# Order of the score, subtraction and P V matmuls in a fused attention and mixture-of-experts kernel

## The chip, the cores and the metric

The kernel runs on the 8 NeuronCores of one Trainium2 chip. Every core does the same program on its own 2 of the 16 batch rows, and no core talks to another. The metric is the device time of one execution in microseconds, that of the slowest core. The kernel before took 46.89 us, the median of 3 runs (46.66 to 46.99).

## The reference

For each of 16 batch rows, `x` is a matrix of 64 channels by 256 positions. Cut to what matters:

```python
x = x + xattn(layernorm(x), ctx)          # 16 batch rows, 2 on each core
x = x + ffn(layernorm(x))                 # 8 experts, top 2, and one shared expert

def xattn(mask, encodings):               # H = 8 heads of width 8, t = 256 positions
    q, k, v = split(mask.T @ w_in.T + b_in)
    scores = q @ k.T / sqrt(8)            # 256 x 256 for each batch row and head
    scores = where(abs(i - j) <= 64, scores, -big)
    o = softmax(scores) @ v
    o = relu((o @ w_out.T + b_out).T) * encodings
    return o.T @ w_ct + b_ct
```

The attention is a band of half width 64, so for each half of 128 queries (or keys) only 192 keys (or queries) count.

## The kernel before, in words

A core has 2 batch rows x 8 heads = 16 heads in all, worked on in `ROUNDS` = 4 rounds of `G` = 4 heads. Head g of a round lives on the 32 partitions of row group g, so that the four heads' matmuls use four separate quarters of TensorE's rows. `FIRST` is the pair of heads (0, 1), `SECOND` the pair (2, 3). All semaphore waits and the order of instructions on every engine are written out by hand.

A round r goes through these steps:

1. `score(r, g, qt)` (L509): the scores of head g, queries on the partitions, one f32 matmul of 192 columns for each half `qt`, into the bank `s_ps[g]`. The trace shows each f32 matmul as two records.
2. `maxima(r, g)` (L313, VectorE): adds the band and takes the row maximum of each half, then frees `s_ps[g]` through `max_done`. Behind the first half of head 0 of the next round stands `max_head(r)`, behind the second half `max_rest(r)`, which put the maxima of round r into `mparts` as two bf16 parts.
3. `turn_max(r)` (L557): eight small matmuls turn `mparts`, so that the maxima lie along a row; ScalarE copies them to `mrow` (L206), in the last round VectorE does (L359).
4. `score_t(r, g, kt)` (L515): the scores once more, keys on the partitions, into `t_bank(r, g)`. It needs the bank that the exponential of the round before read.
5. `less_max(r, pair)` (L567): subtracts the maxima by a matmul of `mrow` with -1 on top of the transposed scores; the last of its four matmuls, that of the pair's second head, tells ScalarE (`t_done`).
6. `exp` (L208, ScalarE): the exponential of a pair, 768 elements a partition, into `pt`. GpSimd cuts the band out of it (L270, L272); for the second pair of round 2 VectorE does it (`band_last`, L354), and in the last round TensorE adds the band ahead of the exponential (`band_t`, L540).
7. `outputs(j)` (L579): P times V of round j, eight f32 matmuls into a bank of its own. VectorE then transposes (L324), takes reciprocals of the sums (L328) and divides (L332): three instructions a round, here called a trio. `turn_back` (L339) ends it, and the product with `w_o` (L662) follows.

The order on TensorE in before: in round r's turn of the loop the scores of round r+1 for `FIRST` are issued together with the transposed scores of round r-1 for `SECOND` (`both`), then `less_max(r-1, SECOND)`; then the scores of round r+1 for `SECOND` with the transposed scores of round r for `FIRST`, ahead of which PE waits for the exponential of round r-1; then `turn_max(r)` and `less_max(r, FIRST)`. P V of round 0 stands behind the turn of round 2, P V of round 1 behind the turn of round 3, those of rounds 2 and 3 behind the last subtraction. `keep_warm` are matmuls on constants whose result nobody reads.

After attention come the layernorm, the experts and the output, L662 to L734, which the change does not touch.

## Time and profile before

| | |
|---|---|
| median of 3 runs | 46.89 us (46.66 to 46.99) |
| the profiled execution | 46.79 us, slowest core 44.8 us from first to last instruction |
| spans of the 8 cores | 43.9 to 44.8 us |
| PE busy on the slowest core | 38.7 us, 86% of the span |
| VectorE | 30.0 us, 67% |
| ScalarE | 16.4 us, 37% |
| GpSimd | 11.0 us, 25% |
| the rounds of attention | about 7 to 24 us of the span |

PE's busy share is not its load: the records of concurrent heads overlap, and their ends are modelled. In the rows below a time is a start, in microseconds from the first instruction of that core, so times of two cores can't be laid side by side, only differences. "PE" is TensorE, "DVE" VectorE, "ACT" ScalarE. In brackets stands how long the engine had been idle, and whom it waited for.

### The profile page before, as it was taken

What the parts mean: (1) busy time and instruction counts of PE and PEld (TensorE: products, weight loads), DVE (VectorE), ACT (ScalarE), POOL (GpSimd) and SP (SyncE); (2) the same over time, 40 slices, a digit from 0 to 9 for tenths busy, and PEclk for the clock granted to TensorE, in tenths of its full rate; (3) what the DMA queues carried; (4) which work ended last, traced back from release to release, by engine and by line L of the source; (5) the groups of instructions that cost most, each with busy time, mean ns of one, the idle gap of its engine ahead of it and who ended that gap; (6) DMA issues with size and microseconds to landing.
All of it is one profiled execution on the core that took longest, in us unless ns stands there. A gap on an engine that the chain in (4) does not pass through costs nothing.

```text
span 44.7 us, 1149 instructions; the slowest of 8 cores (43.9 to 44.8 us)
## 1 busy us (share of the span) xinstructions
PE 38.9 (87%) x417; PEld 28.0 (63%) x417; DVE 30.0 (67%) x153; ACT 16.4 (37%) x38; POOL 11.0 (25%) x30
## 2 busy tenths in 40 slices
PE   2998597999999599999998999799999999999500
PEld 1321184745577267654643977699999998998300
DVE  2006332599977969974976958508769989978920
ACT  2900019855168477377652000533241222201000
POOL 4900484500006959948000000230000000000000
PEclk9999999999999999999999999999999999999998
DMA  0294899999899988100000000000000000000012
GB/s 0 67 183 32 232 261 302 337 297 313 272 305 346 363 329 320 66 0 15 0 0 0 0 0 0 0 0 0 15 0 0 0 0 0 0 0 0 0 51 66
DMA packets 1444, 4.66 MB, mean 104 GB/s; under 512 B 160, under 2 KB 928, under 8 KB 1056
## 3 DMA queue, kind: packets, MB, share of 16 engines
q1 hardware_dynamic: 1296, 4.54, 35.2%
q10 hardware_dynamic: 144, 0.07, 0.5%
q8 instruction: 3, 0.05, 0.4%
q14 instruction: 1, 0.01, 0.0%
HBM read 4.47 MB, written 0.13 MB: 103 GB/s over the span
## 4 chain that ended last, share of the span: by engine, by line
PE 70%; DMA 6%; ACT 6%; DVE 5%; issue 4%; POOL 1%; DVEq 1%; ACTq 0%; POOLq 0%
PE s_ps L510 13%; PE s_ps L688 11%; PE t_ps L688 7%; DMA xin<-x 6%; PE t_ps L574 4%; PE t_ps L714 4%; PE t_ps L516 4%; PE s_ps L594 3%; PE t_ps L487 3%; PE s_ps L714 2%; DVE acc L425 2%; ACT pt L211 2%; PE t_ps L670 2%; PE t_ps L563 2%; PE t_ps L501 2%
## 5 line engine op out<-in xcount | busy, mean ns | idle before, releaser
L316 DVE CUSTOM_DVE_ANT_0 masked<-s_ps,masks 128x192 f32<-128x192 f32 x32 | 9.6, 351 | 2.4 <-PE s_ps L510 2.4
L487 PE MATMUL t_ps<-const-bfloat16-1.0 128*128 128x512 bf16 (+1 forms) x16 | 5.9, 473 | 1.3 <-PEq L797 0.8
L510 PE MATMUL s_ps<-k,qm 32*128 32x192 f32 x64 | 6.5, 343 | 0.5 <-ACT k L188 0.2
L211 ACT ACTIVATE pt<-t_ps 128x768 f32<-128x768 f32 x7 | 5.7, 811 | 2.4 <-PE t_ps L574 2.4
L516 PE MATMUL t_ps<-qm,k 32*128 32x192 f32 x56 | 6.4, 346 | 0.0
L510 PEld LDWEIGHTS s_ps<-k,qm 32*128 32x128 f32 x64 | 4.6, 184 | 2.0 <-issue 1.3
L270 POOL TENSOR_SCALAR_AFFINE_SELECT pt<-pt 128x128 f32<-128x128 f32 (+1 forms) x10 | 3.5, 350 | 6.5 <-ACT pt L211 6.5
L688 PE MATMUL s_ps<-xn2T,wffn 128*128 128x128 f32 x32 | 4.9, 279 | 0.0
L688 PEld LDWEIGHTS s_ps<-xn2T,wffn 128*128 128x128 f32 x32 | 4.5, 191 | 0.5 <-issue 0.2
L516 PEld LDWEIGHTS t_ps<-qm,k 32*128 32x128 f32 x56 | 4.4, 184 | 0.0
L487 PEld LDWEIGHTS t_ps<-const-bfloat16-1.0 128*128 128x128 bf16 x16 | 1.6, 114 | 4.4 <-issue 2.4
L237 ACT ACTIVATE th<-s_ps 128x128 f32<-128x128 f32 x7 | 1.9, 276 | 5.3 <-PE s_ps L688 5.3
L688 PE MATMUL t_ps<-xn2T,wffn 128*128 128x128 f32 x24 | 3.7, 275 | 0.0
L248 POOL TENSOR_TENSOR rs<-ve,mhalf 128x1 f32<-128x1 f32 x2 | 1.1, 562 | 10.1 <-DVE ve L292 10.1
L272 POOL TENSOR_SCALAR_AFFINE_SELECT pt<-pt 128x256 f32<-128x256 f32 (+1 forms) x10 | 3.5, 350 | 0.0
L688 PEld LDWEIGHTS t_ps<-xn2T,wffn 128*128 128x128 f32 x24 | 3.2, 192 | 0.0
L574 PE MATMUL t_ps<-mrow,minus 2*128 2x192 bf16 x28 | 2.6, 244 | 0.6 <-ACT mrow L206 0.5
L316 DVE DVE_READ_ACCUMULATOR2_ANT mx<- 128x1 f32 x32 | 2.6, 81 | 0.0
L714 PE MATMUL t_ps<-wffn,g 128*128 128x256 f32 x8 | 2.5, 390 | 0.0
L574 PEld LDWEIGHTS t_ps<-mrow,minus 2*128 2x128 bf16 x28 | 1.1, 93 | 1.9 <-ACT mrow L206 1.4
L714 PE MATMUL s_ps<-wffn,g 128*128 128x256 f32 x8 | 2.2, 380 | 0.0
L223 ACT COPY xcT<-s_ps 128x128 f32<-128x128 f32 x2 | 0.5, 266 | 4.7 <-PE s_ps L674 4.7
(119 smaller groups left out, 71.2 us busy)
## 6 DMA issues: line engine op xcount, KB each, us to landing
wffn<-w_ffn SPq DMA_DIRECT2D x3, 1152.0 KB, 13.0
masks<-pack_masks SPq DMA_DIRECT2D x1, 320.0 KB, 5.5
late<-pack_late SPq DMA_DIRECT2D x1, 205.0 KB, 6.1
early<-pack_early SPq DMA_DIRECT2D x1, 133.0 KB, 3.8
xin<-x SPq DMA_DIRECT2D x1, 128.0 KB, 2.8
ctx<-ctx_in SPq DMA_DIRECT2D x1, 128.0 KB, 5.9
out<-acc ACTq DMA_DIRECT2D x1, 64.0 KB, 1.6
out<-acc SPq DMA_DIRECT2D x1, 64.0 KB, 1.6
```

Of the source, the lines that this page charges most:

```text
L211: act.activation(pt[:, r, pair[0]:pair[1] + 1, :, :].rearrange("p g t w -> p g (t w)"), ps_all[:, :, 0:2 * W], ACT.Exp, scale=float(D) ** ...
L237: act.activation(th[:, i, :], hidden_slot(i)[0], ACT.Tanh, scale=0.5).then_inc(S["tanh_done"], 1)
L270: pool.affine_select(out=low, in_=low, compare_op=ALU.is_ge, fill=0.0, base=BAND - BAND * kt, pattern=[[0, 2], [1, edge]], channel_multipl ...
L272: ins = pool.affine_select(out=high, in_=high, compare_op=ALU.is_ge, fill=0.0, base=BAND + BAND * kt - edge, pattern=[[0, 2], [-1, W - edge]],
L316: ins = dve.tensor_tensor_reduce(masked[:, r, g, qt, :], s_ps[g][:, W * qt:W * qt + W], band[:, qt, :], 1.0, NEG, ALU.add, ALU.max, mx[:, ...
L487: pe.matmul(bank[:, 0:width], ones, ones_row[:, 0:width], start=True, stop=True)
L510: ins = pe.matmul(s_ps[g][:, W * qt:W * qt + W], qm[rows(g), r, P * qt:P * qt + P], k32[rows(g), BAND * qt:BAND * qt + W], start=True, sto ...
L516: pe.matmul(t_bank(r, g)[:, W * kt:W * kt + W], k32[rows(g), P * kt:P * kt + P], qm[rows(g), r, BAND * kt:BAND * kt + W], start=kt == 0, s ...
L574: ins = pe.matmul(t_bank(r, g)[:, W * kt:W * kt + W], minus[32 * g:32 * g + 2, :], mrow[32 * g:32 * g + 2, r, BAND * kt:BAND * kt + W], st ...
L594: ins = pe.matmul(pv_bank[j][rows(g), BAND * kt:BAND * kt + W], v[:, kt, b, G * hh + g, :], pt[:, j, g, kt, :], start=kt == 0, stop=kt == ...
L688: return pe.matmul((h1, h3)[n], wffn[:, e, (2 * n + c) * P:(2 * n + c + 1) * P], xt[:, c, :], start=(c == 0), stop=(c == 1))
L714: pe.matmul(down_slot(i), g_[:, i, :], wffn[:, ORDER[i], 4 * P:], start=True, stop=True).then_inc(S["down_done"], 1)
```

## The change

It reorders matmuls on TensorE and one pair of instructions on VectorE; what is computed stays the same.

- Scores are issued head by head, each as soon as its own maxima are done. Head 0's scores of round r+1 stand between `turn_max(r-1)` and `less_max(r-1, FIRST)`, with half of the transposed scores of round r-1's second pair; head 1's behind that subtraction, with the other half; head 2's in front of the wait for the exponential; head 3's behind it with the transposed scores of the first pair.
- The two `keep_warm` matmuls behind the turn of round 0 are gone.
- `outputs(0)` moves from behind `turn_max(2)` to behind `turn_max(3)` and the band; `outputs(1)` from behind `turn_max(3)` to behind the last subtraction, in front of `outputs(2)` and `outputs(3)`.
- In the last turn `less_max(2, FIRST)` stands between the two halves of the transposed scores, and `turn_max(3)` ahead of `band_t(FIRST)`.
- On VectorE the cast of the last `mrow` stands ahead of the first transpose of P V results.

The core of the diff:

```diff
             for r in range(last):
-                wait_scores(r + 1, FIRST)
                 if r == 0:
-                    scores(1, FIRST)
+                    wait_scores(1, 1)
+                    for n in range(2):
+                        for g in FIRST:
+                            score(1, g, n)
                     keep_warm(WARM_SCORES, t_ps[1])
                 else:
+                    wait_scores(r + 1, 0)
                     wait_scores_t(r - 1, SECOND)
-                    both(r + 1, FIRST, r - 1, SECOND)
+                    score(r + 1, 0, 0)
+                    for g in SECOND:
+                        score_t(r - 1, g, 0)
+                    score(r + 1, 0, 1)
+                    less_max(r - 1, FIRST)
+                    wait_scores(r + 1, 1)
+                    for n in range(2):
+                        score_t(r - 1, SECOND[n], 1)
+                        score(r + 1, 1, n)
                     less_max(r - 1, SECOND)
-                wait_scores(r + 1, SECOND)
+                wait_scores(r + 1, 2)
+                for n in range(2):
+                    score(r + 1, 2, n)
+                wait_scores(r + 1, 3)
                 wait_scores_t(r, FIRST)
-                both(r + 1, SECOND, r, FIRST)
+                for n in range(2):
+                    for g in FIRST:
+                        score_t(r, g, n)
+                    score(r + 1, 3, n)
                 turn_max(r)
-                if r == 0:
-                    keep_warm(WARM_ROWS, t_ps[3])
-                if r + 1 == last:
-                    outputs(0)
-                less_max(r, FIRST)
...
+                if kt == 0:
+                    less_max(last - 1, FIRST)
             less_max(last - 1, SECOND)
+            turn_max(last)
             pe.wait_ge(S["bandb_ready"], 1)
             band_t(FIRST)
-            turn_max(last)
-            outputs(1)
+            outputs(0)
             less_max(last, FIRST)
             wait_scores_t(last, SECOND)
             scores_t(last, SECOND)
             band_t(SECOND)
             less_max(last, SECOND)
-            outputs(2)
-            outputs(3)
+            for j in range(1, ROUNDS):
+                outputs(j)
```

Where it moves instructions, first place: TensorE from the turn of round 1 to the turn of round 2, in before. L510 are scores (into `s_ps`), L516 transposed scores (into `t_ps`), L574 the subtraction, L563 the turn, "x2" counts matmuls.

```order
L563 MATMUL t_ps<-identb,mparts 32x128 x8
L574 MATMUL t_ps<-mrow,minus 128x192 x4
L510 MATMUL s_ps<-k,qm 128x192 x2
L516 MATMUL t_ps<-qm,k 128x192 x2
L510 MATMUL s_ps<-k,qm 128x192 x2
L516 MATMUL t_ps<-qm,k 128x192 x2
L574 MATMUL t_ps<-mrow,minus 128x192 x4
L510 MATMUL s_ps<-k,qm 128x192 x2
L516 MATMUL t_ps<-qm,k 128x192 x2
L510 MATMUL s_ps<-k,qm 128x192 x2
L516 MATMUL t_ps<-qm,k 128x192 x2
L563 MATMUL t_ps<-identb,mparts 32x128 x8
```

The same stretch of TensorE in the changed kernel, up to head 2's scores (there L551 is the turn and L562 the subtraction):

```order
L551 MATMUL t_ps<-identb,mparts 32x128 x8
L510 MATMUL s_ps<-k,qm 128x192
L516 MATMUL t_ps<-qm,k 128x192 x2
L510 MATMUL s_ps<-k,qm 128x192
L562 MATMUL t_ps<-mrow,minus 128x192 x4
L516 MATMUL t_ps<-qm,k 128x192
L510 MATMUL s_ps<-k,qm 128x192
L516 MATMUL t_ps<-qm,k 128x192
L510 MATMUL s_ps<-k,qm 128x192
L562 MATMUL t_ps<-mrow,minus 128x192 x4
L510 MATMUL s_ps<-k,qm 128x192 x2
```

Head 0's two score matmuls and half of the second pair's transposed scores have come between the turn and the subtraction, and the second pair's subtraction is followed by head 2's scores alone.

Second place: TensorE's tail in before, from the turn of round 3. L594 are the P V matmuls, L542 the band.

```order
L563 MATMUL s_ps<-identb,mparts 32x128 x8
L594 MATMUL t_ps<-pt,v 32x192 x8
L574 MATMUL s_ps<-mrow,minus 128x192 x4
L516 MATMUL t_ps<-qm,k 128x192 x4
L542 MATMUL t_ps<-bandb,identb 128x384 x2
L574 MATMUL t_ps<-mrow,minus 128x192 x4
L594 MATMUL t_ps<-pt,v 32x192 x8
L594 MATMUL s_ps<-pt,v 32x192 x8
```

The tail in the changed kernel, where L582 are the P V matmuls and L537 the band:

```order
L551 MATMUL s_ps<-identb,mparts 32x128 x8
L537 MATMUL s_ps<-bandb,identb 128x384 x2
L582 MATMUL s_ps<-pt,v 32x192 x8
L562 MATMUL s_ps<-mrow,minus 128x192 x4
L516 MATMUL t_ps<-qm,k 128x192 x4
L537 MATMUL t_ps<-bandb,identb 128x384 x2
L562 MATMUL t_ps<-mrow,minus 128x192 x4
L582 MATMUL t_ps<-pt,v 32x192 x16
L582 MATMUL s_ps<-pt,v 32x192 x8
```

The P V of round 0 has taken the place of that of round 1, and three P Vs instead of two stand behind the last subtraction.

## Rows read from the trace of the kernel before

**Rows 1.** Spans and mean granted TensorE clock of two cores.

```profile
core 3: 44.5 us, clock 1.000
core 4: 44.8 us, clock 0.995
```

**Rows 2.** PE's timeline, core 4, then core 2: start, duration, line [idle before].

```profile
18.95 0.33 PE L574 MATMUL t_ps<-mrow,minus 2*128 2x192 bf16 x3
19.91 0.24 PE L574 MATMUL t_ps<-mrow,minus 2*128 2x192 bf16 x1 [0.64 <-issue]
...
18.70 0.33 PE L574 MATMUL t_ps<-mrow,minus 2*128 2x192 bf16 x3
19.39 0.24 PE L574 MATMUL t_ps<-mrow,minus 2*128 2x192 bf16 x1 [0.36 <-issue]
```

**Rows 3.** Timeline of PE on core 3, rounds 0 to 2.

```profile
11.66 0.29 PE L563 MATMUL t_ps<-identb,mparts 128*32 128x128 bf16 x8
...
12.44 0.34 PE L574 MATMUL t_ps<-mrow,minus 2*128 2x192 bf16 x4
...
14.63 0.29 PE L563 MATMUL t_ps<-identb,mparts 128*32 128x128 bf16 x8
15.41 0.34 PE L574 MATMUL t_ps<-mrow,minus 2*128 2x192 bf16 x4 [0.48 <-ACT mrow L206]
15.53 0.43 PE L516 MATMUL t_ps<-qm,k 32*128 32x192 f32 x2
15.59 0.53 PE L510 MATMUL s_ps<-k,qm 32*128 32x192 f32 x4
...
16.29 0.33 PE L574 MATMUL t_ps<-mrow,minus 2*128 2x192 bf16 x4
16.75 0.43 PE L510 MATMUL s_ps<-k,qm 32*128 32x192 f32 x2
...
17.61 0.29 PE L563 MATMUL t_ps<-identb,mparts 128*32 128x128 bf16 x8
```

**Rows 4.** Timeline of ScalarE on core 3; x2 is two exponentials in a row.

```profile
14.98 0.37 ACT L206 CAST mrow<-t_ps 128x256 bf16<-128x256 f32 x1 [0.38 <-PE t_ps L563]
15.79 1.68 ACT L211 ACTIVATE pt<-t_ps 128x768 f32<-128x768 f32 x2 [0.43 <-PE t_ps L574]
...
18.86 1.69 ACT L211 ACTIVATE pt<-t_ps 128x768 f32<-128x768 f32 x2 [0.54 <-PE t_ps L574]
21.32 0.81 ACT L211 ACTIVATE pt<-s_ps 128x768 f32<-128x768 f32 x1 [0.77 <-PE s_ps L574]
```

**Rows 5.** Timeline of VectorE on core 3, first head of rounds 2 and 3.

```profile
13.58 0.36 DVE L316 CUSTOM_DVE_ANT_0 masked<-s_ps,masks 128x192 f32<-128x192 f32 x1 [0.57 <-PE s_ps L510]
...
16.46 0.36 DVE L316 CUSTOM_DVE_ANT_0 masked<-s_ps,masks 128x192 f32<-128x192 f32 x1 [0.41 <-PE s_ps L510]
...
17.17 0.19 DVE L310 TENSOR_TENSOR mparts<-mx,mparts 128x8 bf16<-128x8 f32 x1
```

**Rows 6.** Timeline of PE on core 3, the tail.

```profile
17.73 0.82 PE L594 MATMUL s_ps<-pt,v 128*32 128x192 f32 x16
18.48 0.34 PE L574 MATMUL t_ps<-mrow,minus 2*128 2x192 bf16 x4
...
20.18 0.82 PE L594 MATMUL t_ps<-pt,v 128*32 128x192 f32 x16
20.94 0.25 PE L574 MATMUL s_ps<-mrow,minus 2*128 2x192 bf16 x2
20.95 0.43 PE L516 MATMUL t_ps<-qm,k 32*128 32x192 f32 x2
...
22.50 0.86 PE L594 MATMUL t_ps<-pt,v 128*32 128x192 f32 x16
...
25.75 0.38 PE L662 MATMUL s_ps<-oT,late 128*128 128x128 f32 x1
```

**Rows 7.** Timeline of VectorE on core 3, transposes of rounds 1, 2, 3 and turning back.

```profile
21.99 0.44 DVE L324 STREAM_TRANSPOSE o<-t_ps 128x256 f32<-128x256 f32 x1
...
23.43 0.45 DVE L324 STREAM_TRANSPOSE o<-t_ps 128x256 f32<-128x256 f32 x1 [0.50 <-PE t_ps L594]
...
24.40 0.45 DVE L324 STREAM_TRANSPOSE o<-s_ps 128x256 f32<-128x256 f32 x1
...
25.38 0.50 DVE L339 STREAM_TRANSPOSE oT<-o 128x128 f32<-128x128 f32 x2
```

More of the change, by code:

```diff
@@ L23 @@
 WARM_Y = 1
-WARM_SCORES, WARM_ROWS = 1, 2
+WARM_SCORES = 1
 RAW = 2
@@ L355, in band_last @@
                                   ALU.min).then_inc(S["last_band_done"], 1)
-            turn_outputs(0)
             dve.wait_ge(S["mt_done"], ROUNDS)
@@ L360, in _ @@
                             turned(ROUNDS - 1)).then_inc(S["last_mrow_ready"], 1)
+            turn_outputs(0)
             reciprocal(0)
@@ L518, in score_t, with wait_scores @@
                           skip_group_check=True)
-            def wait_scores(r, pair):
+            def wait_scores(r, g):
                 if r == 0:
@@ L525, in wait_scores @@
                     pe.wait_ge(S["q_ready"], r)
-                    pe.wait_ge(S["max_done"], maxed(r - 1, pair[1]))
+                    pe.wait_ge(S["max_done"], maxed(r - 1, g))
             def wait_scores_t(r, pair):
@@ L533, in wait_scores_t @@
                     pe.wait_ge(S["exp_done"], exped(r - 1, pair))
-            def scores(r, pair):
-                for qt in range(2):
-                    for g in pair:
-                        score(r, g, qt)
             def band_t(pair):
@@ L548, in scores_t @@
                         score_t(r, g, kt)
-            def both(r, pair, rt, pair_t):
-                for n in range(2):
-                    for g in pair:
-                        score(r, g, n)
-                    for g in pair_t:
-                        score_t(rt, g, n)
             def turn_max(r):
@@ L598, in _ @@
             for pair in (FIRST, SECOND):
-                wait_scores(0, pair)
+                wait_scores(0, pair[1])
                 for qt in range(2):
```

## The prediction

> **What bounds the kernel now.** First the spans of the cores [rows 1]: the slowest is core 4 with 44.8 us, and the execution took 46.79 us, so 1.99 us lie around the span. Core 4 is special. Its tail holds an idle of 0.64 us between the third and the fourth matmul of one call of `less_max` [rows 2], where the code has no wait; core 2 has 0.36 at the same matmul [rows 2], core 3 none. I therefore read the stages on core 3, 44.5 us, the longest span without that gap, and add the gap back at the end.
>
> Next the timelines of PE and ScalarE, for the cycle of a round. PE turns the maxima (L563) at 14.63 and again at 17.61 [rows 3], a period of 2.98 us. In between stand, one behind another: 0.35 to the copy of `mrow` on ScalarE at 14.98 [rows 4], `less_max` at 15.41, the exponential at 15.79, which takes 0.81 for one pair (a single one stands at 21.32) and ends at 16.60; PE's next block of transposed scores at 16.75; and 0.86 for it, to 17.61. Every link waits for the one before, so PE and ScalarE together make a ring of 2.98 us. VectorE isn't in it: the maxima of round 2 reach `mparts` at 17.17 + 0.19 = 17.36 [rows 5], 0.25 before PE uses them, and VectorE idles 0.57 and 0.41 us in the two rounds. It has slack that nobody waits for.
>
> The third view is the tail. On PE [rows 6]: the P V of round 0 at 17.73, `less_max` of round 2 at 18.48, the P V of round 1 at 20.18, the last transposed block at 20.95, the P V of round 2 at 22.50. On VectorE [rows 7]: each P V result costs a transpose, a reciprocal and a division. Those of round 1 start at 21.99, those of round 2 at 23.43 after 0.50 us of idle, those of round 3 at 24.40, and the turning back at 25.38; PE's product with `w_o` starts at 25.75 [rows 6]. So from 23.43 on VectorE is what everything waits for, at 24.40 - 23.43 = 0.97 us a round. Round 1's share was paid before the 0.50 us idle, in time that nobody waited for.
>
> **The change, part by part.**
>
> *Head 0 between the turn and the subtraction.* In before, PE has nothing between L563 and `less_max`, and `less_max` starts as soon as `mrow` is there: 15.41 - 14.63 = 0.78. Now score(r+1, 0) stands between them, two f32 matmuls on row group 0, the group that `less_max` of head 0 also needs. What they cost: a block of two such matmuls per head ran from 15.53 to the next `less_max` at 16.29, 0.76 us [rows 3]. The next such block ran to the turn, 16.75 to 17.61 = 0.86, so the passage from 32-row to full-height tiles costs 0.10. The turn itself passed PE on after 17.73 - 17.61 = 0.12 [rows 3, 6]. So head 0's scores start 0.22 behind L563, and its row group is free 0.22 + 0.76 = 0.98 behind L563, against 0.78 now: `less_max` of head 0 and with it the exponential come 0.20 later, once behind each of the turns of rounds 0 and 1. In round 0 of before two warm matmuls stood there, and `less_max` came 12.44 - 11.66 = 0.78 behind the turn too [rows 3], so removing them gives nothing. Bounds: 0 from below (a ring where the exponential doesn't wait for head 0), 0.42 for the two rounds from above if the first pass starts as late as 0.23. I take 0.40.
>
> Round 2 has only one transposed matmul per head in that place, half of the block; it ends some 0.22 + 0.44 = 0.66 behind the turn, under the 0.78, and costs nothing. But there the P V of round 0 leaves: it had held `less_max` until 18.48 - 17.61 = 0.87 [rows 3, 6]. That gives 0.09 back.
>
> *Head 1, head 2 in front of the exponential's wait, head 3.* They shift scores forward for VectorE's sake. Head 2's scores now run while PE waits for the exponential; the block behind the wait has six matmuls and not eight, but each row group in it still takes two in a row, so the 0.86 stays. What they shorten is the 0.57 and 0.41 of VectorE's idle [rows 5], and those are off the ring. I price this at nothing; it is covered by the 0.25 us that `mparts` is early, and heads 1 and 2 wait only for maxima that are done long before.
>
> *Tail, up to the last exponential.* The exponentials of round 2 started at 18.86 and took 1.69 together on this core, to 20.54 [rows 4]. With +0.40 - 0.09 = +0.31 they end at 20.85. The last transposed block needs the second of them: 16.75 - 16.60 = 0.15 later, 21.00. In before it stood behind the P V of round 1 and came at 20.95. PE's own way there: `less_max` of round 2's first pair at 17.61 + 0.40 + 0.78 = 18.8, the last pair's about 0.5 behind it (one matmul a head, half of 0.76, and its subtraction), 0.3 to the turn, about 0.5 for turn and band, 0.76 for the P V of round 0 (20.94 - 20.18), near 21.0 too: the P V of round 0 just hides behind the exponential, with no slack to speak of. The cast of `mrow`, now ahead of the first transpose, has the 0.76 of that P V to hide in. So the last block moves by +0.05, and PE's first P V behind the last pair from 22.50 to 22.55.
>
> *Tail, P Vs of rounds 1 to 3 behind the last pair.* Before: one P V at 22.50 and one released by the last exponential; VectorE got the first at 23.43. Now the P V at 22.55 is that of round 1, VectorE starts its trio at 23.48, and three trios and not two follow: 3 x 0.97 = 2.91, turning back at 26.39, against 25.38. PE's own part (three P Vs of at most 0.76 each) ends by 24.9, ahead of the third trio's transpose at 25.42, and is hidden; the last exponential follows the last subtraction, takes 0.81 and is over when the third is due. The product with `w_o` comes at 26.76 and not at 25.75: +1.01. Behind it nothing is changed.
>
> Sum on a core without the gap: +0.05 + 0.97 = +1.01 us (rounding), core 3 from 44.5 to 45.5. Core 4 without its gap would be near 44.0, so a gap of that size there would now pass as hidden or bring it to the same 45.5 at most. Slowest span 45.5, and 1.99 around it: **47.5 us**. The profiled execution, 46.79, stood 0.10 under the median of 46.89; against that median 47.5 is +1.3%.
>
> One rule bears on the 0.40. The rows show that matmuls of other row groups start out of program order: L516 of heads 2 and 3 starts at 15.53, ahead of L510 of heads 0 and 1 at 15.59, which stands ahead of it in the code [rows 3]. The signal to the exponential is on head 1's last matmul, whose row group is free early. If it fired when that one is done, the exponential wouldn't wait for head 0's. The Trainium skill, page "TensorE: Matmul & The Clock Gate", section "The mechanism", says that matmuls start and end strictly in program order. By that rule the signal waits for head 0, as I assumed, and the sum is +1.01; without it the ring keeps 2.98 and the sum is the first rival's. The trace contradicts the rule for the starts (15.53 before 15.59) and shows nothing of the ends.
>
> **The rivals.**
>
> A. *The ring doesn't grow.* Head 0's scores start faster or the exponential doesn't wait for them. For it: row groups are independent in the rows above. Against it: four passes on the group of head 0 have to be finished before its subtraction. Then the exponentials of round 2 end at 20.54 - 0.09 = 20.45, the last block starts at 20.60, 0.35 earlier than 20.95, and the third trio still costs 0.97: +0.62, span 45.1, time 47.1.
>
> B. *Faster: VectorE was in the ring after all.* If the turn is held by `mparts` in ways that the 0.25 us hides, then filling its idle shortens two rounds by 0.57 and 0.41. With A's 0.35 that is -1.33 in front of the third trio: -1.33 + 0.97 = -0.36, span 44.1, time 46.1 (46.4 if half of it comes). It decides once the last transposed block starts over 0.97 earlier than 20.95. Against it: L563 starts 0.25 after `mparts` in round 2.
>
> C. *The gap moves to where it counts.* The gap at one and the same matmul on two cores looks tied to the place in PE's instruction stream and to a busy DMA side, and the same number of instructions is now reached inside the first P V. The last block has no slack behind that P V, so a gap of 0.5 to 0.87 there (19.91 - 18.95 less the 0.09 of one step [rows 2]) on one of the slower cores comes on top: 48.0 to 48.4. Against it: PE gets there about 0.9 us later than before, when what was late may have come.
>
> **How the numbers follow.** Forecast (ring grows, third trio laid bare) 0.62, giving 47.3 to 47.7; A 0.20 at 47.1; C 0.10 at 48.0 and more; B 0.08 at 46.1 to 46.4. Low end 46.9 takes in A with its own spread, high end 48.0 takes in C; B and a larger C are left out. About 1%, 0.47 us, is what a measurement of this kernel can tell from no change: the bounds are 46.42 and 47.36. Slower: most of the forecast and C, 0.62; same: A and the low edge of the forecast, 0.30; faster: B, 0.08.
>
> **What would show it.** Right: on a core without gap VectorE's last three transposes stand 0.97 apart with no idle between them, the first about 0.9 behind the first P V that follows the last subtraction; the turns of rounds 0, 1 and 2 stand 3.18 apart and not 2.98; `less_max` of head 0 trails that of head 1; VectorE's 0.57 and 0.41 are smaller or gone. Wrong: turns under 2.9 apart (B), or 2.98 apart (A), or the product with `w_o` less than 0.6 later against the first turn. A gap inside the first P V followed by a late last block would be C.

## The result and the profile after

| | before | after |
|---|---|---|
| median of 4 runs | 46.89 us (46.66 to 46.99) | 47.45 us (47.19 to 47.61) |
| ratio after / before | | 1.012, 95% interval 1.0077 to 1.0163 |
| the profiled execution | 46.79 us | 47.61 us |
| turn 0 to turn 2, each core without an idle stretch | 5.95 us | 6.32 us |
| turn 2 to the product with `w_o` | 8.14 us | 8.47 us |
| both together | 14.09 us | 14.79 us |

The changed kernel is 1.2% slower (0.56 us), by over 1% as a central value, with an interval that reaches under 1%. The last three lines are differences between starts on one core. They agree among the undisturbed cores of a kernel within about 0.02 us, which is why the experiments below are read by them. They grew by 0.70 and the median by 0.56: three cores of before carry the idle stretch of [rows 2] in the profiled execution (core 4, its slowest, takes 8.97 from turn 2 to `w_o`), and none of the changed kernel does. That this makes the whole difference was not separated. "Turn 2" is the turning of round 2's maxima.

In the changed kernel L551 is the turn (L563 in before), L562 the subtraction `less_max` (L574), L582 are the P V matmuls (L594), L537 the band (L542) and L665 the product with `w_o` (L662). First the spans of two cores, answering to [rows 1]:

```profile
core 3: 44.9 us, clock 0.995
core 5: 45.6 us, clock 1.000
```

Core 3 grew by 0.4 us and not by the 1.0 that was forecast for it; the slowest span is 45.6. Core 5's turn 0 starts 12.14 us into its span, core 3's 11.48, and behind it both do the same. No core of this execution shows the idle stretch of [rows 2].

PE's timeline on core 3, rounds 0 to 2, answering to [rows 3]: start, duration, line, "x" matmuls.

```profile
11.48 0.29 PE L551 MATMUL t_ps<-identb,mparts 128*32 128x128 bf16 x8
11.71 0.42 PE L510 MATMUL s_ps<-k,qm 32*128 32x192 f32 x1
...
12.26 0.25 PE L562 MATMUL t_ps<-mrow,minus 2*128 2x192 bf16 x1
12.30 0.32 PE L510 MATMUL s_ps<-k,qm 32*128 32x192 f32 x1
12.36 0.24 PE L562 MATMUL t_ps<-mrow,minus 2*128 2x192 bf16 x1
...
12.46 0.33 PE L562 MATMUL t_ps<-mrow,minus 2*128 2x192 bf16 x2
...
14.65 0.29 PE L551 MATMUL t_ps<-identb,mparts 128*32 128x128 bf16 x8
...
17.81 0.29 PE L551 MATMUL t_ps<-identb,mparts 128*32 128x128 bf16 x8
```

The turns stand 3.17 and 3.16 apart. The subtraction begins 0.78 behind the turn, as before, but only with head 1's two matmuls (12.26 and 12.36); head 0's two (the row at 12.46) wait for their row group, 0.98 behind the turn.

ScalarE on core 3, answering to [rows 4]; in brackets its idle time and whom it waited for:

```profile
12.84 1.51 ACT L211 ACTIVATE pt<-t_ps 128x768 f32<-128x768 f32 x2 [0.63 <-PE t_ps L562]
...
16.00 1.51 ACT L211 ACTIVATE pt<-t_ps 128x768 f32<-128x768 f32 x2 [0.63 <-PE t_ps L562]
...
18.96 1.51 ACT L211 ACTIVATE pt<-t_ps 128x768 f32<-128x768 f32 x2 [0.43 <-PE t_ps L562]
21.11 0.81 ACT L211 ACTIVATE pt<-s_ps 128x768 f32<-128x768 f32 x1 [0.64 <-PE s_ps L562]
22.40 0.81 ACT L211 ACTIVATE pt<-t_ps 128x768 f32<-128x768 f32 x1 [0.48 <-PE t_ps L562]
```

The exponential waits 0.63 for the subtraction in rounds 0 and 1 and 0.43 in round 2, where head 0 has half a block less ahead of it: the 0.20 of a round. A pair of exponentials takes 1.51 and not the 1.68 of before, since the second one's scores are ready when the first ends.

VectorE in round 2, answering to [rows 5]:

```profile
15.82 0.36 DVE L316 CUSTOM_DVE_ANT_0 masked<-s_ps,masks 128x192 f32<-128x192 f32 x1 [0.41 <-PE s_ps L510]
...
16.46 0.19 DVE L310 TENSOR_TENSOR mparts<-mx,mparts 128x8 bf16<-128x8 f32 x1
```

`mparts` is ready at 16.65 and used at 17.81, 1.16 before it is needed (0.25 in before). In the rounds VectorE gained slack where nobody waited for it; in the last turn, as run 1 will show, somebody did.

PE's tail on core 3, answering to [rows 6]:

```profile
19.29 0.29 PE L551 MATMUL s_ps<-identb,mparts 128*32 128x128 bf16 x8
19.51 0.50 PE L537 MATMUL s_ps<-bandb,identb 128*128 128x384 bf16 x2
19.94 0.86 PE L582 MATMUL s_ps<-pt,v 128*32 128x192 f32 x16
20.73 0.26 PE L562 MATMUL s_ps<-mrow,minus 2*128 2x192 bf16 x2
20.74 0.43 PE L516 MATMUL t_ps<-qm,k 32*128 32x192 f32 x2
...
22.29 1.51 PE L582 MATMUL t_ps<-pt,v 128*32 128x192 f32 x32
23.62 0.83 PE L582 MATMUL s_ps<-pt,v 128*32 128x192 f32 x16
...
26.28 0.71 PE L665 MATMUL s_ps<-oT,late 128*128 128x128 f32 x4
```

The last transposed block stands 20.74 - 17.81 = 2.93 behind turn 2 (before: 20.95 - 17.61 = 3.34). It comes right behind the P V and the subtraction, and not behind the exponential of round 2, which was over at 18.96 + 1.51 = 20.47. From the first P V behind the last subtraction to `w_o` it is 26.28 - 22.29 = 3.99 (before: 25.75 - 22.50 = 3.25).

VectorE's tail on core 3, answering to [rows 7]; L324 is the transpose that opens each trio, L354 the band of round 2:

```profile
20.87 0.45 DVE L324 STREAM_TRANSPOSE o<-s_ps 128x256 f32<-128x256 f32 x1 [0.81 <-PE s_ps L582]
...
21.73 0.95 DVE L354 TENSOR_TENSOR pt<-pt,inside 128x768 f32<-128x768 f32 x1
23.22 0.45 DVE L324 STREAM_TRANSPOSE o<-t_ps 128x256 f32<-128x256 f32 x1 [0.53 <-PE t_ps L582]
...
24.08 0.44 DVE L324 STREAM_TRANSPOSE o<-t_ps 128x256 f32<-128x256 f32 x1
...
24.94 0.44 DVE L324 STREAM_TRANSPOSE o<-s_ps 128x256 f32<-128x256 f32 x1
...
25.91 0.51 DVE L339 STREAM_TRANSPOSE oT<-o 128x128 f32<-128x128 f32 x2
```

The three trios follow without idle, 0.86 apart and not 0.97. That is the number to hold against the forecast's sum.

### The profile page after: what moved, and what is told of

It is laid out like the page before. It is cut to its first block, busy times and chain, and to the rows that moved or that the text cites. A ratio compares the mean times of both kernels' runs of the same rounds, so it can differ in the third digit from the quotient of the medians.

```text
span 45.6 us, 1148 instructions; the slowest of 8 cores (44.6 to 45.6 us)
## 1 busy us (share of the span) xinstructions
PE 40.6 (89%) x413; PEld 30.4 (67%) x415; DVE 30.3 (66%) x153; ACT 16.1 (35%) x38; POOL 11.1 (24%) x30
## 4 chain that ended last, share of the span: by engine, by line
PE 72%; DVE 15%; issue 4%; ACT 3%; DVEq 1%; ACTq 0%
PE s_ps L510 11%; PE s_ps L691 11%; PE t_ps L487 10%; PE t_ps L516 8%; PE t_ps L691 7%; DVE masked L316 5%; PE t_ps L717 4%; DVE o L324 3%; PE t_ps L501 3%; PE t_ps L562 2%; PE s_ps L717 2%; PE t_ps L582 2%; DVE acc L425 2%; PE s_ps L582 2%; PE t_ps L673 2%
## 5 line engine op out<-in xcount | busy, mean ns | idle before, releaser
L510 PE MATMUL s_ps<-k,qm 32*128 32x192 f32 x64 | 8.9, 342 | 0.6 <-DVE mx L316 0.3
L510 PEld LDWEIGHTS s_ps<-k,qm 32*128 32x128 f32 x64 | 6.7, 184 | 1.6 <-issue 0.8
L516 PE MATMUL t_ps<-qm,k 32*128 32x192 f32 x56 | 7.2, 356 | 0.0
L487 PE MATMUL t_ps<-const-bfloat16-1.0 128*128 128x512 bf16 (+1 forms) x12 | 5.0, 588 | 0.8 <-PEq L800 0.8
L516 PEld LDWEIGHTS t_ps<-qm,k 32*128 32x128 f32 x56 | 4.4, 183 | 0.7 <-issue 0.6
L562 PE MATMUL t_ps<-mrow,minus 2*128 2x192 bf16 x28 | 2.8, 243 | 0.0
L392 DVE SCALAR_TENSOR_TENSOR u<-th,s_ps 128x128 f32<-128x128 f32 x7 | 2.0, 282 | 0.3 <-ACT th L237 0.3
```

The lines of the kernel that those rows point to most:

```text
L392: dve.scalar_tensor_tensor(out=u[:, i, :], in0=th[:, i, :], scalar=1.0, in1=hs[:, i, :] if i < RAW else hidden_slot(i)[0], op0=ALU.add, op ...
L487: pe.matmul(bank[:, 0:width], ones, ones_row[:, 0:width], start=True, stop=True)
L510: ins = pe.matmul(s_ps[g][:, W * qt:W * qt + W], qm[rows(g), r, P * qt:P * qt + P], k32[rows(g), BAND * qt:BAND * qt + W], start=True, sto ...
L516: pe.matmul(t_bank(r, g)[:, W * kt:W * kt + W], k32[rows(g), P * kt:P * kt + P], qm[rows(g), r, BAND * kt:BAND * kt + W], start=kt == 0, s ...
L562: ins = pe.matmul(t_bank(r, g)[:, W * kt:W * kt + W], minus[32 * g:32 * g + 2, :], mrow[32 * g:32 * g + 2, r, BAND * kt:BAND * kt + W], st ...
```

## The experiments

The theory after the result: the loss is the ring's +0.37, plus a third P V behind the last subtraction that costs less than 0.97, minus something that the new order buys in the tail. The rivals are given with each run. All starts below are read on cores without an idle stretch (run 11 apart, which is about that stretch); times are medians, each with a ratio to runs of before on the same chip (46.86 to 46.93 us).

| kernel | two rounds | turn 2 to `w_o` | sum | us | ratio (95% interval) |
|---|---|---|---|---|---|
| before | 5.95 | 8.14 | 14.09 | 46.89 | |
| after | 6.32 | 8.47 | 14.79 | 47.45 | 1.012 (1.0077 to 1.0163) |
| 1 tail only | 5.94 | 8.86 | 14.80 | 47.38 | 1.0105 (1.0067 to 1.0143) |
| 2 rounds only | 6.32 | 8.16 | 14.48 | 47.28 | 1.006 (1.0025 to 1.0094) |
| 3 head 0 behind | 5.93 | 9.05 | 14.98 | 47.82 | 1.0193 (1.0148 to 1.0237) |
| 4 half of head 0 ahead | 5.93 | 8.69 | 14.62 | 47.21 | 1.0059 (1.0027 to 1.0091) |
| 5 other pair ahead | 6.07 | 9.09 | 15.16 | 47.58 to 51.09 | not used |
| 6 a trio early | 6.32 | 8.27 | 14.59 | 47.23 | 1.0089 (1.0054 to 1.0123) |
| 7 and its P V left out | 6.32 | 8.14 | 14.46 | 47.14 | 1.0049 (1.0025 to 1.0074) |
| 8 P V 1 in front | 6.32 | 8.38 | 14.70 | 47.41 | 1.0128 (1.0088 to 1.0168) |
| 9 half ahead, P Vs as before | 5.93 | 8.16 | 14.09 | 47.01 | 1.0029 (0.9995 to 1.0062) |
| 10 no warm matmuls | 5.94 | 8.13 | 14.07 | 46.76 | 0.9963 (0.9933 to 0.9993) |
| 11 twenty records more | 5.94 | 8.39 to 9.48 | | 48.26 | one run |
| 12 merged | 5.93 | 8.12 | 14.05 | 46.99 | 0.9991 (0.9951 to 1.0031) |

### Each half of the change alone (runs 1 and 2)

Run 1 is before with the change's P V and VectorE moves; run 2 the changed kernel with the P Vs, the last turn's subtraction and VectorE's pair as in before.

```diff
 # run 1, in before
-                if r + 1 == last:
-                    outputs(0)
...
             turn_max(last)
-            outputs(1)
+            outputs(0)
...
             less_max(last, SECOND)
+            outputs(1)
             outputs(2)
```

```diff
 # run 2, in the changed kernel
+                if r + 1 == last:
+                    outputs(0)
+            less_max(last - 1, FIRST)
...
-                if kt == 0:
-                    less_max(last - 1, FIRST)
...
-            outputs(0)
+            outputs(1)
...
-            for j in range(1, ROUNDS):
-                outputs(j)
+            outputs(2)
+            outputs(3)
```

> The kernel before with the P Vs placed as in the changed one: P V of round 0 behind the turn of round 3, that of round 1 behind the last subtraction, and VectorE's cast of mrow ahead of the first transpose. The rounds stay as before. My theory (two separate prices: rounds +0.38, laid-bare third trio the rest): turns stay 2.98 apart, VectorE has three trios behind the last subtraction, product with w_o 0.33 later against the turn of round 2, so +0.3 us over before, about 47.2. Rival (the rounds carry the whole loss, the third trio is hidden): 46.9, no change.

> The changed kernel with its rounds, but P V of round 0 behind the turn of round 2 (followed by the subtraction of the first pair), P V of round 1 behind the turn of round 3, as before. Theory: turns 3.16 apart, two trios behind the last subtraction: +0.38 over before, about 47.3. Rival (the tail carries the whole loss): 46.9. Second rival (VectorE's shorter idle is worth something once the tail is as before): under 46.8.

Run 2 came as expected: the ring pays 0.37 and the tail nothing. Run 1 costs 0.71 in the traces, more than the 0.33 expected, and as much as the whole change. So the two halves don't add up: 0.71 + 0.39 = 1.10, and the change costs 0.70. The 0.40 between them is in turn 2 to the last exponential: 5.00 us in before, 4.99 in run 1, 5.03 in run 2, and 22.40 - 17.81 = 4.59 in the changed kernel.

Run 1 and the changed kernel have one P V in that stretch, before and run 2 have two. So run 1 took a P V away and gained nothing. This is its core 4 behind turn 2, PE and then VectorE:

```profile
17.59 0.30 PE L563 MATMUL t_ps<-identb,mparts 128*32 128x128 bf16 x8
18.36 0.34 PE L574 MATMUL t_ps<-mrow,minus 2*128 2x192 bf16 x4 [0.48 <-ACT mrow L206]
18.58 0.43 PE L516 MATMUL t_ps<-qm,k 32*128 32x192 f32 x2
```

```profile
18.36 0.08 DVE L316 DVE_READ_ACCUMULATOR2_ANT mx<- 128x1 f32 x1
```

The subtraction comes 0.77 behind the turn and not 0.87 as in before. But the transposed block behind it (L516) comes 0.99 behind the turn, as in before. The code has it wait for the maxima of head 2 of round 3, and VectorE finishes these at 18.36 + 0.08 = 18.44, 0.85 behind the turn. In the changed kernel head 0's early scores have these maxima done before the turn, and the block starts 0.22 behind it:

```profile
18.03 0.43 PE L516 MATMUL t_ps<-qm,k 32*128 32x192 f32 x2
```

In run 2 the maxima are early too, but P V 0 fills the time behind the turn. So two things end at nearly the same time behind turn 2, the P V of round 0 and VectorE's maxima, and only taking away both moves the block.

From the last exponential's start to `w_o` it is 3.14 with two P Vs behind the last subtraction (before, run 2) and 3.87 with three (after, run 1): +0.73 for the third, whatever the rounds do.

### What the subtraction waits for (runs 3, 4 and 5)

```diff
 # run 3, in the changed kernel          (run 4 moves only the second of the two)
-                    score(r + 1, 0, 0)
                     for g in SECOND:
                         score_t(r - 1, g, 0)
-                    score(r + 1, 0, 1)
                     less_max(r - 1, FIRST)
+                    score(r + 1, 0, 0)
+                    score(r + 1, 0, 1)
```

```diff
 # run 5, in the changed kernel
-                    score(r + 1, 0, 0)
-                    for g in SECOND:
-                        score_t(r - 1, g, 0)
-                    score(r + 1, 0, 1)
+                    for n in range(2):
+                        for g in SECOND:
+                            score_t(r - 1, g, n)
                     less_max(r - 1, FIRST)
                     wait_scores(r + 1, 1)
                     for n in range(2):
-                        score_t(r - 1, SECOND[n], 1)
+                        score(r + 1, 0, n)
                         score(r + 1, 1, n)
```

> The changed kernel with both of head 0's score matmuls behind the subtraction of the first pair, not ahead of it. Theory (row group 0 is busy when mrow arrives): turns back to 2.98 apart, 0.38 faster than the changed kernel, about 47.1. Rival (the rounds grew for another reason, head 1's or head 2's scores in front of the waits, or the missing warm matmuls): 47.45, turns 3.16 apart.

> The changed kernel with one of head 0's two score matmuls ahead of the subtraction and one behind. Theory: one matmul needs 0.22 + 0.44 = 0.66 behind the turn and mrow 0.78, so it is free: turns 2.98 apart, about 47.1. Rival (any score ahead of the subtraction delays it, by the change between full-height and 32-row tiles): turns between 2.98 and 3.16 apart, about 47.3.

> The changed kernel with both halves of the second pair's transposed scores (row groups 2 and 3) ahead of the first pair's subtraction (row groups 0 and 1), and none of head 0's scores ahead of it. Theory (the order in the program only delays a subtraction by what stands on its own row groups, so matmuls on other row groups don't hold it back): turns 2.97 us apart. Rival (a matmul can't be done before all those ahead of it in the program are, whatever rows they use): turns 3.1 to 3.2 apart, the exponential's signal behind the transposed scores. In both, head 0 comes late, and the last turn waits for its maxima as in the run with head 0 behind the subtraction, so 47.7 to 48.0 us.

Both of head 0's f32 matmuls ahead cost 0.19 a round, one costs nothing: the ring is back to 2.97 in runs 3 and 4. But run 3 is slower than the changed kernel. PE's timeline of run 3 on core 3, behind turn 2:

```profile
17.28 0.30 PE L551 MATMUL t_ps<-identb,mparts 128*32 128x128 bf16 x8
18.27 0.43 PE L516 MATMUL t_ps<-qm,k 32*128 32x192 f32 x2 [0.70 <-DVE mx L316]
...
19.33 0.29 PE L551 MATMUL s_ps<-identb,mparts 128*32 128x128 bf16 x8
```

Head 0 first, or last, decides when VectorE starts on round 3's maxima. Late, the transposed block waits 0.70 for them, and turn 3 follows turn 2 by 2.05 and not by 1.48. The expectation for run 3, which priced VectorE at nothing, missed this. So moving head 0 ahead is what makes the 1.48 possible. Ahead with both matmuls, its price is the ring's 0.19 a round; ahead with one (run 4), turn 3 follows by 1.69 and the ring pays nothing.

Run 5 asks whether a completion waits for earlier matmuls on other row groups. Two cores had a granted clock of 0.894 and 0.956 in that profile, and its times spread from 47.58 to 51.09, so the time isn't used; this is core 3, at 1.000. PE, then ScalarE:

```profile
12.78 0.25 PE L562 MATMUL t_ps<-mrow,minus 2*128 2x192 bf16 x2
12.82 0.33 PE L516 MATMUL t_ps<-qm,k 32*128 32x192 f32 x2
12.87 0.24 PE L562 MATMUL t_ps<-mrow,minus 2*128 2x192 bf16 x2
```

```profile
13.23 1.51 ACT L211 ACTIVATE pt<-t_ps 128x768 f32<-128x768 f32 x2 [0.51 <-PE t_ps L562]
```

The L516 matmuls are ahead of L562 in the program, on other row groups. L562 starts at 0.78 behind the turn (12.00), so the other groups don't hold its start. The exponential comes 0.08 behind the end of the L516 row (12.82 + 0.33 = 13.15), 1.23 behind the turn against 1.15 in run 3. The turns are 3.04 and 3.03 apart, between the two expectations: the other pair costs 0.06 to 0.08, head 0 itself 0.19. A signal that waits for what is ahead of it gives both sizes; independent row groups give 2.97.

The Trainium skill, page "TensorE: Matmul & The Clock Gate", section "The mechanism", has matmuls start and end strictly in program order. For the ends this case agrees: in the changed kernel head 1's last subtraction, which carries the signal, ends at 12.36 + 0.24 = 12.60, and the exponential starts at 12.84, just behind head 0's end at 12.79; in before it started 0.04 behind the signal's matmul (15.79, after 15.41 + 0.34). The ends are modelled, but the starts tell the same: from the start of the signal's matmul to the exponential it is 0.48 in the changed kernel and 0.28 in before. For the starts the case disagrees with the rule again: head 1's last matmul (12.36) starts ahead of head 0's (12.46).

### Who carries the third P V (runs 6, 7 and 8)

```diff
 # run 6, in the changed kernel, VectorE
             band_last()
-            for j in range(1, ROUNDS):
+            dve.transpose(o1[:, 1, :, :].rearrange("p a b -> p (a b)"), pv_bank[0][:, 0:T]).then_inc(S["o1_ready"], 1)
+            reciprocal(1)
+            divide(1)
+            for j in range(2, ROUNDS):
 # run 7: run 6, and on TensorE
-            for j in range(1, ROUNDS):
+            for j in range(2, ROUNDS):
                 outputs(j)
 # run 8, in the changed kernel
             outputs(0)
+            outputs(1)
             less_max(last, FIRST)
...
-            for j in range(1, ROUNDS):
-                outputs(j)
+            outputs(2)
+            outputs(3)
```

> The changed kernel, except that VectorE transposes, inverts and divides for round 1 right behind round 0, from round 0's bank, so that this trio lies in time in which VectorE idles. TensorE's matmuls are all there, in the same order; round 1's own P V is computed, but its result is left out of the output (round 0's is taken twice). It splits the price of the third P V behind the last subtraction. Theory (VectorE's third trio is what costs): last two trios start when their P Vs end; w_o product about 8.09 us behind turn 2 instead of 8.47 (-0.38), about 47.1 us against 46.86 before. Rival (TensorE's eight extra matmuls carry it): w_o stays at 8.4 to 8.5 behind turn 2, and the time at 47.4 to 47.5.

> The run with round 1's trio done early, and TensorE's eight matmuls of round 1's P V left out as well, so that two P Vs stand behind the last subtraction as in before (round 1's result in the output is round 0's). It splits what is left of the third P V's price. Theory (the third P V costs on both engines: about 0.35 us because the last P V starts behind two others at 1.22 behind the last exponential instead of 0.87, and about 0.4 on VectorE): the last P V starts 0.87 behind the last exponential's start, the w_o product 3.14 behind it, 7.74 behind turn 2, 0.53 less than with the trio alone taken away, 46.6 to 46.8 us. Rival (the last P V is held by the last exponential whatever stands ahead of it, so only VectorE counted): w_o stays at 8.2 to 8.3 behind turn 2, 47.2 us.

> The changed kernel with the P V of round 1 in front of the last turned maxima's subtraction too, directly behind that of round 0; only rounds 2 and 3 stand behind the last subtraction. Theory (what is behind the last exponential counts, and two P Vs there cost 3.14 us from its start to w_o as before): the last block of TensorE goes out about 0.5 us later behind two P Vs, exponential of the last pair starts about 5.2 us behind turn 2 instead of 4.60, and w_o 8.39 behind turn 2, within 0.1 us of the changed kernel's 8.47: 47.3 to 47.5 us. Rival (P Vs in front are free, since the subtraction waits for mrow anyway): exponential still at 4.60, w_o at 7.75, about 46.8 us, as fast as before.

Taking VectorE's trio out of the way gives back 0.20, half of the 0.38 that the theory said; the rival said 0. VectorE in run 6, core 3:

```profile
22.52 0.44 DVE L364 STREAM_TRANSPOSE o<-s_ps 128x256 f32<-128x256 f32 x1
...
23.79 0.45 DVE L324 STREAM_TRANSPOSE o<-t_ps 128x256 f32<-128x256 f32 x1 [0.33 <-PE t_ps L585]
...
24.65 0.44 DVE L324 STREAM_TRANSPOSE o<-s_ps 128x256 f32<-128x256 f32 x1
```

Now VectorE idles 0.33 and waits for PE: P V 2 has to queue behind P V 1. Taking P V 1 from PE too gives back another 0.13 and not 0.53. PE in run 7, core 3:

```profile
22.70 0.86 PE L585 MATMUL t_ps<-pt,v 128*32 128x192 f32 x16 [0.46 <-DVE pt L354]
23.34 0.86 PE L585 MATMUL s_ps<-pt,v 128*32 128x192 f32 x16
```

P V 2 waits 0.46 for the band of round 2, which VectorE cuts (L354). In the changed kernel this band is late: it starts 21.73 - 17.81 = 3.92 behind turn 2, in before 3.51, because it queues behind the trio of round 0, and that trio idles 0.81 for P V 0. In the changed kernel itself the wait is hidden behind P V 1, so this is a third bound just under the other two. PE, VectorE's trios and VectorE's band each hold the last P Vs when another is taken away, and none of them alone is worth the 0.73.

Run 8 came as expected: with P V 1 moved to the front again the last exponential goes from 4.59 to 5.25, and `w_o` follows it by 3.13. P Vs in front aren't free, since PE has no idle time between turn 2 and the last subtraction of the changed kernel; in front it costs 5.25 - 4.59 = 0.66, what one P V takes on PE (the two of the row at 22.29 take 23.62 - 22.29 = 1.33).

### Can the two be had together (runs 9, 10 and 12)

Run 9 is run 2 with only one of head 0's matmuls ahead of the subtraction. Run 10 is before without the two warm matmuls:

```diff
                 turn_max(r)
-                if r == 0:
-                    keep_warm(WARM_ROWS, t_ps[3])
```

Run 12 is run 9 with P V 1 behind the last subtraction, the band of round 2 ahead of round 0's trio, and one reciprocal and one division for rounds 2 and 3:

```diff
 # run 12, VectorE
-            for j in range(1, ROUNDS):
-                turn_outputs(j)
-                reciprocal(j)
-                divide(j)
+            turn_outputs(2)
+            turn_outputs(3)
...
+            dve.reciprocal(rden[:, 2:4, :], o1[:, 2:4, :, D]).then_inc(S["rden_ready"], 1)
...
+            dve.tensor_tensor(o2[:, :, 2:4, :].rearrange("p t j d -> p j t d"), o1[:, 2:4, :, 0:D],
+                              rden[:, 2:4, :].unsqueeze(3).to_broadcast([P, 2, T // 32, D]),
+                              ALU.mult).then_inc(S["o2_ready"], 1)
```

> The changed kernel's rounds with one half of head 0's scores ahead of the subtraction instead of both, and the P Vs and the last turn's trio where they stand in before. Theory: turns 2.97 us apart (5.93 for two, as in the run with half of head 0 ahead), tail as before, w_o about 8.15 behind turn 2, sum 14.1 as in before, so 46.8 to 46.95 us: no difference from before. Rival (the early half of head 0 and of the transposed scores buys something in the tail by itself, as it does in the changed kernel): w_o at 7.8 to 7.9 behind turn 2, 46.5 to 46.6 us, faster than before.

> Before without the two keep-warm matmuls behind the turn of round 0. Theory (they are free): turns 2.97 apart, granted clock 1.00 on all cores without a gap, 46.8 to 46.95 us. Rival (they keep the clock up, or their absence lets the first subtraction leave earlier): granted clock below 0.99 somewhere in rounds 1 and 2 and a time above 47.0, or turn 0 to turn 2 shorter than 5.9 and a time below 46.7.

> A version built from what the runs showed: the rounds of the run with half of head 0's scores ahead of the subtraction (turns 2.97 apart); P V 0 behind turn 2, P V 1 behind the last subtraction in front of those of rounds 2 and 3; on VectorE the band of round 2 ahead of round 0's trio, and one reciprocal and one division for rounds 2 and 3 together behind both transposes. Theory (with VectorE's last two trios merged, TensorE sets the end: last maxima's subtraction 2.7 behind turn 2 instead of 3.35, last exponential about 4.4 instead of 5.0, last P V at about 5.6, its transpose at 6.5, w_o product about 8.0 behind turn 2 against 8.15 in before): 46.7 to 46.8 us, ratio about 0.997. Rival (a third P V behind the last subtraction costs more than it frees ahead of it, whoever carries it): w_o at 8.2 to 8.5 behind turn 2, 47.0 to 47.3 us.

Run 9 has before's sum to the hundredth: half of head 0 ahead is free, and it buys nothing while P V 0 stands in turn 2's shadow. Run 10 shows the warm matmuls free in the traces (granted clock 1.00 on seven cores, 0.991 on one; the same starts within 0.02). Its median is 0.4% lower, with an interval that just leaves out 1; the starts don't explain it. One core of its profile shows the idle stretch, by 0.2, and three of before's do, by 0.3 to 0.8; whether the 0.4% comes from that or from chance stays open. Run 12, VectorE and PE on core 2:

```profile
23.41 0.44 DVE L324 STREAM_TRANSPOSE o<-t_ps 128x256 f32<-128x256 f32 x1
23.85 0.45 DVE L324 STREAM_TRANSPOSE o<-s_ps 128x256 f32<-128x256 f32 x1
24.33 0.25 DVE L368 RECIPROCAL rden<-o 128x16 f32<-128x16 f32 x1
24.62 0.29 DVE L370 TENSOR_TENSOR o<-o,rden 128x128 f32<-128x128 f32 x1
```

```profile
22.95 0.83 PE L587 MATMUL s_ps<-pt,v 128*32 128x192 f32 x16
...
25.31 0.71 PE L671 MATMUL s_ps<-oT,late 128*128 128x128 f32 x4
```

The transposes follow each other at 0.44, but the merged pair puts 0.11 between the last transpose and `w_o` (25.31 - 23.85 = 1.46, before 1.35), and the last P V starts 5.76 behind turn 2 (22.95 - 17.19), 0.16 later than expected. `w_o` comes at 8.12, over the theory's 8.0 and under the rival's 8.2. The sum is 14.05 against 14.09: not measurably different from before. No version here is clearly faster than before.

### The idle stretch (run 11)

Before with twenty more records on TensorE:

```diff
+            keep_warm(10, t_ps[3], 32)
             pe.wait_ge(S["x_in"], 16)
```

> Before with ten more keep-warm matmuls of 32 columns ahead of the first projection, where TensorE waits for its input. It asks what sets the place of the idle stretch of 0.3 to 0.9 us which some cores show in front of the fourth matmul of the second pair's subtraction, behind the P V of round 0. Theory (it falls at a fixed count of instructions in TensorE's own stream, so it has to do with fetching them): where it shows, it falls twenty instructions earlier in the program, within the transposed scores or the P V ahead of that subtraction. Rival (something at that subtraction makes it wait): it stays at the subtraction's fourth matmul. If no core shows it, the run tells nothing of it. Time as before.

Run 11, PE on core 0:

```profile
19.48 0.32 PE L517 MATMUL t_ps<-qm,k 32*128 32x192 f32 x1
20.77 0.43 PE L517 MATMUL t_ps<-qm,k 32*128 32x192 f32 x2 [0.97 <-issue]
```

The stretch moved from the subtraction into the transposed block ahead of it. Counted in PE's records (weight loads, matmuls, semaphores), it stands in front of the same one, the 443rd, on cores 1, 2 and 4 of before, core 6 of run 2 and every core of run 11 (on cores 0 and 6 of run 11 the count is 442, since their traces lack a record ahead of it). On core 2 of run 10, where four records less stand ahead, it is the 443rd again, now in the band behind that subtraction. So it is tied to a place in the instruction stream and not to an operation. Here it was on all cores, from 0.19 to 1.28 us between starts, and the time 48.26 in the one run. The Trainium skill, page "Runtime: NRT & Kernel Launch", section "Instruction fetch mechanics", says that an engine's instructions are fetched in blocks of 16 KiB while it runs. The trace's instruction queue with 3 packets and 0.05 MB fits such blocks, and an idle at a fixed count fits an engine that waits for one. That the fetch is late because of the other transfers was not tried.

## Why the prediction was right, and where it was not

The forecast was 47.5 us and the median is 47.45. The working was less good than that: on one core it had +1.01, and the traces show +0.70. That the time came out within 0.05 us is in part luck.

*Ring, +0.40.* Right: +0.37. The subtraction of head 0 starts 0.98 behind the turn, as worked out, and the exponential 0.20 later a round. That its signal waits for head 0 was an assumption; the order of the ends and run 5 bear it out, so rival A (2.98 apart) fell.

*P V 0 leaves turn 2, -0.09.* Wrong as a term of its own. In run 1, with nothing else changed in the rounds, the subtraction did come 0.10 earlier, but the block behind it waited for VectorE's maxima, and the last exponential stands 4.99 behind turn 2, as before.

*Moves of heads 1 to 3, at nothing.* The cover held in the rounds, not in the last turn: there PE's block needs VectorE's maxima of head 2, which end 0.85 behind the turn, and it comes at 0.99 in before as in run 1. "It has slack that nobody waits for" was read from the rounds alone. What the pricing passed over is that early maxima let turn 3 come 1.48 behind turn 2 and not 2.45 (runs 3 and 4: 2.05 and 1.69). The forecast of the last block took that early turn for granted without pricing what made it early, and came out close: it put the block 2.99 behind turn 2, measured 2.93. With the ring it had +0.05 where the traces show 0.37 - 0.41 = -0.04. Its path was another, though: it had the block wait for the second exponential of round 2, and that was over 0.27 ahead of the block (20.47 and 20.74), in before 0.40 ahead (20.55 and 20.95). PE's own chain, which the forecast put "near 21.0 too", sets it.

*The third trio, 0.97.* This is the mis-sized term, and makes 0.23 of the 0.31 too much. From the first P V behind the last subtraction to `w_o` the forecast had 3.25 + 0.97, measured 3.99: the third P V costs 0.74. "From 23.43 on VectorE is what everything waits for, at 0.97 a round" was a misreading. A trio takes 0.86, as the transposes of after show. The 0.97 between the transposes at 23.43 and 24.40 [rows 7] was the distance between two P Vs, 22.50 and 23.48 [rows 6], and the second of them waited for the last exponential (22.61 + 0.81 = 23.42). So VectorE was free 0.11 before its third transpose. Two intervals of 0.86 less one of 0.97 make 0.75. PE's part was hidden, as forecast: the last P V ends at 23.62 + 0.83 = 24.45, ahead of its transpose at 24.94. But it is the next bound: the last P V starts 0.41 behind the end of the last exponential (23.62 against 22.40 + 0.81 = 23.21), in before 0.06, and run 6 shows that without VectorE's share only 0.20 comes back.

*The slowest core.* 45.5 was forecast and 45.6 measured, but for another reason than the sum. In this execution cores 5 to 7 began their rounds late (turn 0 at 12.1 us), where before's latest was 11.80, and that made up for the 0.31 too much. And rival C did not come: no core of the profiled execution shows the stretch. In run 1 it did fall into that P V: on cores 1 and 3 `w_o` came 0.29 later than on the rest. In runs 4 and 6, where P V 0 stands at the same count of instructions as in the changed kernel, it fell there too, on one core each, by 0.20 and 0.42. So C's place was right and its size, 0.5 to 0.87, was not seen.

*Rival B* is out: `mparts` was 1.16 early, and filling VectorE's idle won nothing in the ring. What it won, together with P V 0's leave, was the 0.41 of the last turn, under the 0.97 from which B would decide. The sign of "what would show it" held (three trios without idle, the first 0.93 behind the first P V, turns 3.16 apart, head 0 trailing head 1), its 0.97 did not.

## What to carry to other kernels

The distance between two instructions of an engine is that engine's own period only if nobody released the second one: look at what ended the wait, even where the row shows no idle worth printing, before multiplying the distance by a count. When work is moved behind the last dependence, price it on every engine that handles it, since here removing it from one gave back 0.20 of 0.73 and from both 0.33. And two halves of a reordering can be worth another sum than their parts, where each takes away only one of two waits that end together: here 0.40 us came with both and nothing with either.

## What the runs showed of the hardware

- Matmuls on different row groups start out of program order (15.53 ahead of 15.59 in before), but a completion signal waits for those ahead of it: head 1's subtraction, which carries the signal, ended at 12.60, the exponential came at 12.84, behind head 0's end at 12.79. Work on the same row group ahead of a signal cost 0.19 a round, on other row groups 0.06 to 0.08.
- An idle stretch on TensorE, 0.2 to 1.3 us between two starts, at one and the same record of the stream (the 443rd), on some cores and not on others, which kept that count when records were added or taken away ahead of it. Its cause was not shown.
- Two exponentials in a row on 768 elements took 1.51 us in all in the changed kernel and 1.68 in before, and a single one takes 0.81. That the readiness of the second's input makes the difference is a reading, not an experiment.
